# Attention of the next batch placed inside the feed-forward loop, with gelu built from Square and Tanh

## What was changed

The attention of batch b+1 moves into the feed-forward loop of batch b, for b = 0 to 2. The 32 prepare pieces are spread over the first 12 chunks, three slots in each; chunk 12+t then carries the score maxima of head t, the scores and exponentials of head t-1 and the weighing of head t-2, put between groups of three feed-forward matmuls. All of it runs through the two banks of ringA, one for maxima, weighing and transposes, one for scores. The last two chunks carry the output projection and the second layer norm. Gelu becomes Square (ScalarE), a product (VectorE), Tanh (ScalarE) and another product (VectorE), and the gate bank is held until the last of them. The low parts stay split, tiles 0 and 1 of a head on GpSimd, 2 and 3 on VectorE. The 16 DCA rows of keys and values are projected once for all batches and fetched from DRAM; x has two buffers. The attention of batch 0 stays ahead of the loop, and the loop of batch 3 carries nothing. Loops over heads and chunks are unrolled.

```diff
+PC = 12
...
+        def max_bank(b, tt):
+            return ringA[:, tt % R, :] if b == 0 else ringA[:, 0, :]
+
+        def score_bank(b, k):
+            return ringB[:, k % R, :] if b == 0 else ringA[:, 1, :]
+
+        def weigh_bank(b, p):
+            return ringO[:, p, :] if b == 0 else ringA[:, 0, :]
+
...
+        STEPS = [range(j * NC // (3 * PC), (j + 1) * NC // (3 * PC)) for j in range(3 * PC)]
...
+            def lows(b, h, k):
+                pool.wait_ge(sb_free, (b * H + h) * TT + k + 1)
+                pool.tensor_tensor(phl[:, h % R, 1, k, :], pf[:, k, :], phl[:, h % R, 0, k, :],
+                                   ALU.subtract).then_inc(s_pl, 1)
...
+            for b in range(B):
+                a = b + 1
+                for c in range(NC):
+                    if a < B and 1 <= c - PC <= H:
+                        for k in range(R):
+                            lows(a, c - PC - 1, k)
+                    low(b, c)
...
+            def exps(b, h, k):
+                if b * H + h >= R:
+                    act.wait_ge(s_pv, 2 * (b * H + h - R + 1))
+                if b * H + h > 0 and k < R:
+                    act.wait_ge(s_pl, (b * H + h - 1) * R + k + 1)
+                elif b * H + h > 0:
+                    act.wait_ge(s_pd, b * H + h)
+                act.wait_ge(sb_full, (b * H + h) * TT + k + 1)
+                bank = score_bank(b, k)
+                act.activation(pf[:, k, :], bank, ACT.Exp, scale=exp_scale[:, 0:1])
+                act.activation(phl[:, h % R, 0, k, :], bank, ACT.Exp, scale=exp_scale[:, 0:1]).then_inc(sb_free, 1)
+
...
+            def square(i):
+                act.wait_ge(g_full, i + 1)
+                if i >= R:
+                    act.wait_ge(s_it, i - R + 1)
+                act.activation(gl[:, i % R, :], ringB[:, 0, :], ACT.Square, scale=dsq[:, i % NC:i % NC + 1]).then_inc(s_sqr, 1)
+
+            def tanh(i):
+                act.wait_ge(s_arg, i + 1)
+                act.activation(gl[:, i % R, :], gl[:, i % R, :], ACT.Tanh, scale=dth[:, i % NC:i % NC + 1]).then_inc(s_th, 1)
+
+            def high(i):
+                act.wait_ge(s_it, i + 1)
+                if i >= R:
+                    act.wait_ge(s_wused, i - R + 1)
...
+            for b in range(B):
+                a = b + 1
+                for c in range(NC):
+                    i, t = b * NC + c, c - PC
+                    if a == B:
+                        square(i)
+                        tanh(i)
+                        high(i)
+                    elif t < 0:
+                        square(i)
+                        for p in STEPS[3 * c]:
+                            prepare(a, p)
+                        tanh(i)
+                        for p in STEPS[3 * c + 1]:
+                            prepare(a, p)
+                        high(i)
+                        for p in STEPS[3 * c + 2]:
+                            prepare(a, p)
+                    else:
+                        if t in (6, 10, 14):
+                            turned_ctx(a, (t - 6) // 4)
+                        if 1 <= t <= H:
+                            exps(a, t - 1, 0)
+                        square(i)
+                        if 1 <= t <= H:
+                            exps(a, t - 1, 1)
+                        tanh(i)
+                        if 1 <= t <= H:
+                            exps(a, t - 1, 2)
+                        if t < H:
+                            max_row(a, t)
+                        if 1 <= t <= H:
+                            exps(a, t - 1, 3)
+                        if t == NC - 2 - PC:
+                            turned_ctx(a, 3)
+                        if t == NC - 1 - PC:
+                            high2(a, 0)
+                            high2(a, 1)
+                        high(i)
+                        if t == NC - 1 - PC:
...
...
+            def score_max(b, h, tt):
+                i = (b * H + h) * TT + tt
+                if h == 0 and tt == 0:
+                    pe.wait_ge(s_v, b + 1)
+                    pe.wait_ge(pt_free, (b + 1) * PT_N + 1)
+                if b == 0:
+                    if i >= R:
+                        pe.wait_ge(sa_free, i - R + 1)
+                elif tt > 0:
+                    pe.wait_ge(sa_free, i)
+                elif h >= 3:
+                    pe.wait_ge(s_of, 2 * (b * H + h - 2))
+                elif h > 0:
+                    pe.wait_ge(mr_free, b * H + h)
+                if b > 0 and tt == 0 and h in (6, 10, 14):
+                    pe.wait_ge(tc_free, b * KT + (h - 6) // 4 + 1)
+                pe.matmul(max_bank(b, tt), qT[0:QW, h, tt * P:(tt + 1) * P], kT[0:QW, h, :],
+                          start=True, stop=True).then_inc(sa_full, 1)
...
+            def weigh(b, h, p):
+                pe.wait_ge(s_pl, (b * H + h + 1) * R)
+                pe.wait_ge(s_pd, b * H + h + 1)
+                if b == 0:
+                    if h > 0:
+                        pe.wait_ge(s_of, 2 * (h - 1) + p + 1)
+                elif p == 1:
+                    pe.wait_ge(s_of, 2 * (b * H + h) + 1)
+                elif h + 2 < H:
+                    pe.wait_ge(mr_free, b * H + h + 3)
+                else:
+                    pe.wait_ge(s_of, 2 * (b * H + h))
+                bank, n = weigh_bank(b, p), h % R
+                for j in range(2):
+                    tt = 2 * p + j
+                    for k in range(TT):
...
+            def attend(b, t, s):
+                if s == 0 and t in (6, 10, 14):
+                    turn_ctx(b, (t - 6) // 4)
+                if s in (0, 3, 5, 7) and 1 <= t <= H:
+                    score(b, t - 1, (0, 3, 5, 7).index(s))
+                if s in (1, 2, 4, 6) and t < H:
+                    score_max(b, t, (1, 2, 4, 6).index(s))
+                if s == 8 and t < H:
+                    turn_max(b, t)
+                if s == 9 and 2 <= t <= H + 1:
+                    weigh(b, t - 2, 0)
+                if s == 11 and 2 <= t <= H + 1:
+                    weigh(b, t - 2, 1)
+                if t == NC - 3 - PC and s in (1, 3, 5):
+                    project(b, 0, (s // 2,))
...
+            def aside(b, c, s):
+                if b == B:
+                    return
+                if c >= PC:
+                    attend(b, c - PC, s)
+                elif s % 4 == 3:
+                    for p in STEPS[3 * c + s // 4]:
+                        prepare(b, p)
+
+            def gate_up(b, c, m):
+                i = b * NC + c
+                w = wgu[:, i % R, :].rearrange("p (l m k c) -> p l m k c", l=2, m=2, k=KT)
+                if m == 0:
+                    pe.wait_ge(s_loadg[i % R], i // R * 16 + 16)
+                    if i > 0:
+                        pe.wait_ge(g_free, i)
+                elif i > 0:
+                    pe.wait_ge(s_it, i)
+                for k in range(KT):
+                    for e, (wl, xl) in enumerate(((0, 0), (0, 1), (1, 0))):
+                        j = pe.matmul(ringB[:, m, :], w[:, wl, m, k, :], xT[:, xl, k, :],
+                                      start=(k == 0 and e == 0), stop=(k == KT - 1 and e == 2))
+                    if k == KT - 1:
+                        j.then_inc(u_full if m else g_full, 1)
+                    aside(b + 1, c, m * KT + k)
+
+            def down(b, c, beside):
...
+                pe.wait_ge(s_il, i + 1)
+                if c == 0 and b > 0:
+                    pe.wait_ge(s_ost, b * TT)
+                for tt in range(TT):
+                    for e, (il, wl) in enumerate(((0, 0), (0, 1), (1, 0))):
+                        j = pe.matmul(acc(tt), ihl[:, i % R, il, tt * P:(tt + 1) * P], w[:, wl, :],
+                                      start=(c == 0 and e == 0), stop=(c == NC - 1 and e == 2))
+                    if tt == TT - 1:
+                        j.then_inc(s_wused, 1)
+                    if beside is not None:
+                        aside(b + 1, beside, 2 * KT + tt)
+                    elif b + 1 < B and tt % 2 == 0:
+                        turn_xn(b + 1, R + tt // 2)
...
+            for b in range(B):
+                pe.wait_ge(tl_free, (b + 1) * TT)
+                pe.wait_ge(s_of, 2 * (b + 1) * H)
+                for c in range(NC):
+                    gate_up(b, c, 0)
+                    gate_up(b, c, 1)
+                    if c > 0:
+                        down(b, c - 1, c)
+                    else:
+                        for s in range(2 * KT, 2 * KT + TT):
+                            aside(b + 1, 0, s)
+                down(b, NC - 1, None)
...
+            def lows(b, h):
+                dve.wait_ge(sb_free, (b * H + h + 1) * TT)
+                dve.tensor_tensor(phl[:, h % R, 1, R:TT, :], pf[:, R:TT, :], phl[:, h % R, 0, R:TT, :],
+                                  ALU.subtract).then_inc(s_pd, 1)
...
+            def weighed(b, h, p):
+                dve.wait_ge(s_pv, 2 * (b * H + h) + p + 1)
```

(270 more changed lines are left out.)

658 lines of the change are left out of this document (239 added, 419 removed).

## The program it belongs to

```python
q = _ln((x @ Wq + bq).reshape(b, s1, H, HD), qn_w, qn_b)
...
ctx = _attn(qT, k.transpose(0, 2, 1, 3), v.transpose(0, 2, 1, 3))
ctx_dca = _attn(qT, k_dca.transpose(0, 2, 1, 3), v_dca.transpose(0, 2, 1, 3))
ctx = ctx + DCA_WEIGHT * ctx_dca
return ctx @ Wo + bo
...
gate = jnp.einsum('th,nh->tn', xt, Wg)
up = jnp.einsum('th,nh->tn', xt, Wu)
gelu = jnp.tanh(0.7978845608028654 * (gate + 0.044715 * gate ** 3)) * gate * 0.5 + gate * 0.5
out = jnp.einsum('tn,hn->th', gelu * up, Wd)
...
x = x + jnp.tanh(g_xattn[0]) * attention(_layernorm(x), ctx)
x = x + jnp.tanh(g_ffn[0]) * ffn(_layernorm(x))
```

## Where the time went without the edit

| | |
|---|---|
| time, median of 3 (lowest to highest) | 2041.83 us (2038.83 to 2042.93) |
| profiled execution, span | 2039.8 us |
| PE busy | 1719.4 us, 84% |
| DVE busy | 966.6 us, 47% |
| ACT busy | 843.5 us, 41% |
| POOL busy | 326.9 us, 16% |

### One profiled run, no edit

The page is one execution under the profiler, slowest core; times in us unless marked ns, Lnnn a source line. Parts: engine busy times, 40 slices in busy tenths (PEclk is TensorE's granted clock), DMA queues, the critical chain, the costliest instruction groups (busy, mean ns, idle before and its releaser), DMA issues.

```text
span 2039.8 us, 30597 instructions
## 1 busy us (share of the span) xinstructions
PE 1719.4 (84%) x9560; PEld 879.0 (43%) x9560; DVE 966.6 (47%) x1899; ACT 843.5 (41%) x1296; POOL 326.9 (16%) x290
## 2 busy tenths in 40 slices
PE   1543667789999977889999977799999977799998
PEld 1321334544444434534444434444444445444443
DVE  4999868743452057633451068632541178610101
ACT  3996277622123247522223257431223277422222
POOL 1000013211111123211111123111111123111111
PEclk8555967789999977889999977889999967899999
DMA  7784100012223320022222220022233210023332
GB/s 240 261 271 152 42 1 0 1 47 80 75 93 93 94 89 0 1 62 78 78 92 95 83 84 0 1 78 78 67 104 93 72 68 0 1 88 100 100 108 87
DMA packets 82399, 161.08 MB, mean 79 GB/s; under 512 B 13728, under 2 KB 32672, under 8 KB 82304
## 3 DMA queue, kind: packets, MB, share of 16 engines
q1 hardware_dynamic: 82304, 159.84, 24.5%
HBM read 130.45 MB, written 29.36 MB: 78 GB/s over the span
## 4 chain that ended last, share of the span: by engine, by line
issue 68%; PE 19%; POOL 8%; ACT 2%; DVE 1%; POOLq 1%; DVEq 0%; ACTq 0%; PEldq 0%
PE ringB L908 9%; POOL phl L450 4%; POOL ihl L457 3%; PE ringO L918 2%; PE ringT L918 2%; PE ringO L821 2%; ACT phl L613 1%; PE ringA L755 1%; PE ringA L769 1%; PE ringA L780 1%; ACT pf L612 1%; PE ringB L810 0%; PE ringO L825 0%; DVE pmx L1222 0%; POOL rstd L440 0%
## 5 line engine op out<-in xcount | busy, mean ns | idle before, releaser
L908 PE MATMUL ringB<-xT,wgu 128*128 128x512 f16 x3072 | 693.0, 383 | 3.5 <-ACT xT L640 3.5
L908 PEld LDWEIGHTS ringB<-xT,wgu 128*128 128x128 f16 x3072 | 302.5, 99 | 372.3 <-issue 15.8
L1345 DVE SCALAR_TENSOR_TENSOR it<-ringB,mu,gl 128x512 f32<-128x512 f32 x128 | 96.1, 751 | 764.5 <-PE ringB L908 763.7
L457 POOL TENSOR_TENSOR ihl<-it,ihl 128x512 f16<-128x512 f32 x128 | 159.5, 1246 | 972.9 <-ACT ihl L659 972.9
L655 ACT ACTIVATE gl<-ringB,dg 128x512 f32<-128x512 f32 x128 | 88.0, 687 | 369.5 <-PE ringB L908 369.3
L612 ACT ACTIVATE pf<-ringB,exp_scale 128x512 f32<-128x512 f32 x256 | 179.4, 701 | 122.6 <-PE ringB L810 122.6
L450 POOL TENSOR_TENSOR phl<-pf,phl 128x512 f16<-128x512 f32 x128 | 147.7, 1154 | 439.5 <-ACT phl L613 439.2
L659 ACT ACTIVATE ihl<-it 128x512 f16<-128x512 f32 x128 | 80.6, 630 | 332.4 <-DVE it L1345 332.4
L1222 DVE TENSOR_REDUCE pmx<-ringA 128x32 f32<-128x512 f32 x256 | 164.0, 684 | 74.7 <-PE ringA L780 73.2
L918 PE MATMUL ringO<-wdn,ihl 128*128 128x512 f16 x768 | 186.6, 379 | 0.3 <-POOL ihl L457 0.3
L918 PE MATMUL ringT<-wdn,ihl 128*128 128x512 f16 x768 | 186.6, 379 | 0.0
(11 more groups left out here) (195 smaller groups left out, 1782.3 us busy)
## 6 DMA issues: line engine op xcount, KB each, us to landing
wgu<-wscratch SPq DMA_DIRECT2D x128, 512.0 KB, 4.0
wdn<-wscratch SPq DMA_DIRECT2D x128, 256.0 KB, 2.7
wscratch<-xnT SPq DMA_DIRECT2D x32, 512.0 KB, 2.9
wscratch<-xnT SPq DMA_DIRECT2D x32, 256.0 KB, 2.2
phl<-L_ffn_gate_W_packed_dram SPq DMA_DIRECT2D x32, 128.0 KB, 2.7
phl<-n_L_ffn_up_W_packed_dram SPq DMA_DIRECT2D x32, 128.0 KB, 2.8
xn<-in_x_dram SPq DMA_DIRECT2D x4, 1024.0 KB, 5.2
x_sb<-in_x_dram SPq DMA_DIRECT2D x4, 1024.0 KB, 5.4
```

Of the source, the lines that this page charges most:

```text
L457: pool.tensor_tensor(ihl[:, n, 1, :], it[:, n, :], ihl[:, n, 0, :], ALU.subtract).then_inc(s_il, 1)
L908: i = pe.matmul(ringB[:, m, :], w[:, wl, m, k, :], xT[:, xl, k, :], start=(k == 0 and e == 0), stop=(k == KT - 1 and e == 2))
L1345: dve.scalar_tensor_tensor(it[:, n, :], ringB[:, 1, :], mu[:, bass.ds(c, 1)], gl[:, n, :], ALU.mult, ALU.mult).then_inc(s_it, 1)
```

## Expected

TensorE was taken to bound the loop, with waits for other engines; 224 + 140 + 50 + 6 made about 420 us a batch, taken as 410, saving about 115 over three batches: 1927 us, range 1865 to 1995.

## On the chip

Faster: a run takes 4.8% less time than it did.

The changed kernel takes 1943.62 us (1939.81 to 1946.17) against 2040.33 us before, a ratio of 0.9524 with a 95% interval of 0.9508 to 0.9539: 96.7 us, or 4.8%, faster. The profiled execution spans 1938.1 us.

What follows compares the result with a forecast made beforehand.

Steps and rivals of the forecast that it cites:

- 14 us for each of 16 chunks: Feed-forward loop: 16 full chunks at 14 us, 224 us of a batch's sum.
- 140 for the 12 chunks: Feed-forward loop: 12 chunks with three pieces of prepare at 11.7 us each, 140 us of a batch's sum.
- 56 for the remaining four chunks and the turn of the batch: End of a batch's loop: remaining four chunks at 12 to 13 us, 50 together, plus 6 at the turn.
- The reason given: Full chunks: in-order VectorE and ScalarE, and single banks for maxima, weighing and scores, make TensorE wait; 14 us, not 11.5.
- the 11.5 that were reckoned for TensorE alone: Full chunk: 7.8 us of loop plus some 3.7 us for a head's weighing and turned maxima, at full clock.
- lowered its 420 to 410 us: Batch period: 3 to 10 us a batch possibly overcharged, so 410 us taken instead of about 420.
- 38 were forecast: Gain per batch from attention inside the loop: 38 us, from 447 to 449 us down to 410.
- It allowed 10 us: Outside the three merged batches: first attention, decoding of weights and last loop should stay within 10 us.
- the forecast gain of 115 us: Whole kernel: three batches at 38 us each give about 115 us.
- the 5 us which up and down leave: Gelu in the loop: Square to the second product fits into the 5 us that up and down leave.
- The way to the other side: Loop: waits drop the clock to 0.75, 11.5 us become 15.4, a batch costs 455, kernel 2060 us; chance of slower 0.08.

## Looking back

### Why the prediction was right, and where its sum was off

**The main cause.** Attention alone is a chain through three engines that leaves each of them idle; in the loop its matmuls stand between feed-forward matmuls that are ready, so that the chain runs beside them. With only this placement undone the kernel took 2067.6 us instead of 1943.6, 124 us more. Some 20 of them are that run's own: GpSimd kept an inverse root of the next batch too early in its order, and TensorE waited 6.6 to 6.9 us for GpSimd in each of three loops. So the placement is worth about 104 us, an estimate (124 - 20), and that is more than the whole of the measured 97. In the trace a batch period falls from 450.6 to 413.7 us, TensorE's idle time in it from 41.6 to 33.5 (450.55 - 408.97, 413.65 - 380.15), and its busy time from 409 to 380, as the clock is 1.00 instead of 0.91. The page "Perfetto Trace Analysis" of the Trainium skill, section "Optimization Strategy", says that a kernel whose most-contended engine changes over time may gain by interleaving those regimes. The gain agrees with it; here, though, TensorE has the most busy time in both stages, in the attention 130.6 of 172.2 us with VectorE at 114.4, at a clock of 0.77.

**Is it the clock or the waits?** TensorE is busy for 29 us less a batch, at a higher clock, which looks as if the clock were the cause. It is not by itself: with matmuls that nobody reads added to the attention behind the loop, its heads ran at a clock of 0.97 (0.77 without them), and a head took 7.3 us as against 7.4. The whole kernel became 13 us faster over four attentions, not 124. A head alone is held by ScalarE and VectorE, one behind the other. In the loop TensorE is busy for 12.3 of a full chunk's 13.5 us, and there the clock stays at 1.00; what a lower clock would cost in the loop no run shows.

**The time of a batch.** A chunk is one of the loop's 32 steps. The prediction reckoned 14 us for each of 16 chunks with all parts of a head, 140 for the 12 chunks that carry the next batch's projections and transposes (prepare) and 56 for the remaining four chunks and the turn of the batch: 420. In the second batch only 14 chunks carry all parts; they took 189.0 us, 13.5 each, and the two lighter ones 21.3, so 210.3 where 224 were reckoned. The chunks of prepare took 142.9, the last four chunks and the turn 60.4, and the sum is 413.6. The reason given held: engines that work in order and single banks keep a chunk 2 us above the 11.5 that were reckoned for TensorE alone. In the trace 1.2 us of the 2 are TensorE's idle time (13.50 - 12.30), 0.98 of it ahead of the second tile for the maxima. With VectorE's 1.2 us of low parts moved behind two maxima the chunk fell to 12.7 us and the kernel to 1924.3: of the 2 us, 0.76 hung on the place of one instruction in one engine's order.

**What was mis-sized.** The prediction lowered its 420 to 410 us, as it might be overcharging, and named no term for it; the mean of three periods was 413.8. Against the 449.9 that the periods took before, that is 36 us a batch where 38 were forecast, 7 us over three (115 - 108). It allowed 10 us for the decoding, the first attention and the last loop, and put nothing of them into the sum; the first product came 5.8 us later, because the attention of batch 0 began 8.0 us later (7.6 to 11.4 us in the five traces with the change in them; why, no run shows), and the last loop took 0.7 us more. These make 13 of the 18 us between the forecast gain of 115 us and the measured 97. The other 5 lie between profiled execution and median, 5.5 us apart after and 0.5 before.

**The four-step gelu.** The prediction said that it fits into the 5 us which up and down leave. In the last loop it does (249.6 us, 248.9 before). Beside the pieces of prepare it nearly does: with the one-step gelu in the same placement the 12 chunks of prepare of the second batch took 139.6 us instead of 142.9, and no table was loaded in them. Two of these chunks take 22 us each, which the prediction did not single out. In them VectorE works through the last tile of keys and values and the root of the head sums, and is busy for 32.8 of 44.2 us. The four steps add little to them: with the one-step gelu they took 23.0 and 19.7 us, against 22.4 and 21.8. Yet the four steps are needed: with the one-step gelu in the same placement the kernel took 2011.7 us, as ScalarE loaded a table 104 times instead of once. The Trainium skill's page "ScalarE: Activation LUTs", section "Table sets: the hidden batching unit", has exp and tanh in one set; the single load of the changed kernel agrees. The section "What ACT_TABLE_LOAD costs" gives 1283 ns for the load, which the trace shows too, and about 2.66 us for a switch with its drain. In the run with the one-step gelu, a gelu ended at 1079.41 and the exponential behind the load began at 1080.72, 1.31 us later, so the measurement decides.

**The way to the other side.** The prediction's strongest rival was a loop whose clock falls to 0.75 as waits break TensorE's run, at 2060 us. The clock did not fall: its mean over the second period is 1.00.

### What to carry to other kernels

A stage that no engine fills is worth moving beside a stage that one engine fills, even if that engine gets all of its matmuls: here the 164 us of a batch that stood outside the loop became about 128 us inside it (450.6 and 413.7, each less 286 for a loop with prepare alone: 278.3 to its last product and 7.8 for one chunk more). Before placing it there, look at what both stages ask of ScalarE's tables; functions that share one table made the difference between 97 and 29 us. And then go through each engine's order in one chunk, since a 1.2 us instruction ahead of the one that frees a bank costs TensorE its wait in every chunk: moving it took 19 us off. The same holds when a placement is undone for a test: one 1 us instruction of GpSimd left in its place made TensorE wait 20 us.

### What the runs showed that was not expected

- Matmuls with no reader, put where TensorE waits, raised the clock of a stage from 0.77 to 0.91 and made the kernel 13 us faster, not slower; yet the chain through the other engines kept nearly all that the clock gave.
- After a wait of 4.17 us the same eight matmuls take 6.24 us instead of 3.60, in the first batch's pieces of prepare (the kernel after, timeline):

```profile
501.00 6.24 PE L863 MATMUL ringA<-wq,xnT 128*128 128x512 f32 x8 [4.17 <-DVE phl L1375]
...
509.67 3.60 PE L863 MATMUL ringA<-wq,xnT 128*128 128x512 f32 x8
```

In the second batch the same eight take 5.40 us behind a wait of the same length. The two chunks around the wait take 44.8 us in the first batch at a mean clock of 0.89 and 44.2 us in the second at 0.96 (486.05 to 530.82 and 900.25 to 944.48). So 0.84 us more in these matmuls came with half a microsecond in the chunks; what the slow stretch costs in all stays open.
